# Issuing the x1 fetches of an output stage from ScalarE's DMA queue instead of SyncE's

**Trace summary.** The page is one execution under the profiler, slowest core; times in us unless marked ns, Lnnn a source line. Parts: engine busy times, 40 slices in busy tenths (PEclk is TensorE's granted clock), DMA queues, the critical chain, the costliest instruction groups (busy, mean ns, idle before and its releaser), DMA issues.

```text
span 2070.5 us, 67160 instructions
## 1 busy us (share of the span) xinstructions
PE 1752.0 (85%) x28601; PEld 868.1 (42%) x28602; DVE 1549.1 (75%) x2552; ACT 1210.2 (58%) x1220; POOL 868.5 (42%) x538
## 2 busy tenths in 40 slices
PE   3999999999999999999999999999999993333333
PEld 2555454545454545454545545455555541000000
DVE  3688787878787878777877878788888876566666
ACT  3466565555565556555564656566666654665666
POOL 4555454545454545555555545455555541000000
PEclk9999999999999999999999999999999995555555
DMA  7244444444444444444343444445333225999999
GB/s 169 84 125 124 124 124 124 124 125 124 124 121 107 120 123 120 125 123 125 111 131 100 130 118 124 124 124 135 84 84 84 54 87 180 402 261 386 418 422 249
DMA packets 100620, 318.11 MB, mean 154 GB/s; under 512 B 11584, under 2 KB 45376, under 8 KB 87040
## 3 DMA queue, kind: packets, MB, share of 16 engines
q1 hardware_dynamic: 100352, 313.90, 51.6%
HBM read 191.69 MB, written 122.16 MB: 152 GB/s over the span
## 4 chain that ended last, share of the span: by engine, by line
PE 80%; DMA 9%; SPq 4%; issue 4%; DVE 2%; ACT 1%; POOL 0%; DVEq 0%; ACTq 0%; POOLq 0%
PE conv L487 74%; DMA MK<-mask_dram 8%; PE sums L511 3%; SPq L430 2%; PE conv L572 1%; PE stat L500 1%; SPq L416 1%; SPq L424 1%; DMA XA<-in_x 1%; DVE Y L986 0%; DVE F L986 0%; DMA MB<-mask_dram 0%; DVE S L986 0%; ACT F L680 0%; ACT S L690 0%
## 5 line engine op out<-in xcount | busy, mean ns | idle before, releaser
L487 PE MATMUL conv<-XH,wst 64*64 64x496 f16 (+3 forms) x18432 | 1069.9, 381 | 3.1 <-DVE wst L916 2.6
L487 PEld LDWEIGHTS conv<-XH,wst 64*64 64x64 f16 x18432 | 538.8, 108 | 519.5 <-issue 73.0
L732 POOL TENSOR_TENSOR X<-X,H 128x1024 f32<-128x1024 f32 x128 | 360.9, 2819 | 655.4 <-DVE H L843 655.4
L487 PE MATMUL conv<-XL,wst 64*64 64x496 f16 (+3 forms) x9216 | 546.2, 378 | 0.1
L607 ACT ACTIVATE F<-conv,both 128x1024 f32<-128x1024 f32 x128 | 154.1, 1204 | 379.1 <-PE conv L487 379.1
L487 PEld LDWEIGHTS conv<-XL,wst 64*64 64x64 f16 x9216 | 265.6, 107 | 220.2 <-issue 1.8
L617 ACT ACTIVATE S<-conv,both 128x1024 f32<-128x1024 f32 x128 | 154.1, 1204 | 312.0 <-PE conv L487 307.2
L572 PE MATMUL conv<-MK,spread 128*128 128x512 bf16 x255 | 120.4, 626 | 201.2 <-DVE MK L975 200.6
L859 DVE SCALAR_TENSOR_TENSOR Y<-MB,Y 128x1024 f32<-128x1024 bf16 x128 | 285.9, 2268 | 1.1 <-DMA MB<-mask_dram 1.1
L723 POOL TENSOR_TENSOR XL<-XN,XH 128x1024 f16<-128x1024 f32 x128 | 261.1, 2065 | 14.9 <-ACT XH L599 14.9
L739 POOL TENSOR_TENSOR pw<-ve,power 128x4 f32<-128x4 f32 x67 | 131.2, 1958 | 174.2 <-DVE ve L827 174.2
(11 more groups left out here) (110 smaller groups left out, 1336.2 us busy)
## 6 DMA issues: line engine op xcount, KB each, us to landing
X<-in_x SPq DMA_DIRECT2D x128, 512.0 KB, 6.6
x_dram<-X SPq DMA_DIRECT2D x52, 1024.0 KB, 5.4
X<-x_dram SPq DMA_DIRECT2D x46, 1024.0 KB, 9.4
XA<-in_x SPq DMA_DIRECT2D x128, 256.0 KB, 7.6
MB<-mask_dram SPq DMA_DIRECT2D x128, 256.0 KB, 4.1
out_dram<-Y SPq DMA_DIRECT2D x64, 512.0 KB, 7.0
out_dram<-F SPq DMA_DIRECT2D x32, 512.0 KB, 7.0
out_dram<-S SPq DMA_DIRECT2D x32, 512.0 KB, 7.1
```

What stands on the lines that cost most here:

```text
L487: last = mm(square(to)[:, top:bottom, left:right], wst[rows_of(from_half), TAPS * wpart + tap, outs], source.rearrange("p (a b) -> p a b", ...
L732: nc.gpsimd.tensor_tensor(at, at, pixels(H, h), ALU.add).then_inc(s["x1_ready"], 1)
```

**Starting point.**

- time, median of 3: 2060.43 us (2056.56 to 2063.56)
- the profiled execution: 2072.32 us, its span 2070.5 us
- PE, DVE, ACT, POOL busy: 85%, 75%, 58%, 42% of the span
- DMA transfers of the output stage: 64 x 1 MB put, 46 x 1 MB of x1 fetched, 64 x 8 KB of masks

**Computes.**

```python
# x: (4 sequences x 64 steps, 64 channels, 32, 32), f32
x = x + _L0_conv_ref(_gn(x), conv_w, conv_b, h0)   # x1: group norm, 3x3 conv, gated recurrence over the steps
x = x + _L1_conv_ref(_gn(x))                       # group norm, then a masked batch norm

def _L1_conv_ref(x):                               # mean and var run over all images and unmasked pixels
    m = x.sum(axis=1) != 0
    ...
    inv = 1.0 / jnp.sqrt(var + EPS)
    out = jnp.where(m[:, None], x * inv[None, :, None, None], x)
    ...                                            # pixel (0, 0) apart
```

**Change tried.** SyncE no longer issues the x1 fetches. ScalarE issues the one that refills a place of X as soon as VectorE has read that place (`t_done`), right after its own last addition for the group that was read. The same 46 fetches go into the same places. One of ScalarE's three rounds of twelve groups is written out instead of looped.

```diff
-            def fetch_x1(p):
-                if not p.exists():
-                    return
-                again = p.i is not None or p.plus >= RESIDENT + EARLY + BACK
-                last = p + -(BACK if again else RESIDENT + EARLY)
-                wait_all((s["t_done"], last.value(TILES, TILES)))
-                sp.dma_start(x1_group(p).rearrange("p k x -> p (k x)"), step_of(x1_dram, group_at(p)))\
-                    .then_inc(back_in[(p + -(RESIDENT + EARLY)).slot(RESIDENT)], 16)
...
             for n in range(RESIDENT + EARLY):
                 fetch_masks(At(None, n + 3))
-                if n < RESIDENT:
-                    fetch_x1(At(None, RESIDENT + EARLY + n))
                 put(At(None, n))
...
                     fetch_masks(p + 3)
-                    fetch_x1(p + (BACK - 1))
                     put(p)
...
+            def refill(freed):
+
+                if is_early(freed) or not freed.exists():
+                    return
+                p = freed + (RESIDENT + EARLY if is_resident(freed) else BACK)
+                if not p.exists():
+                    return
+                wait(act, s["t_done"], freed.value(TILES, TILES))
+                act.dma_start(x1_group(p).rearrange("p k x -> p (k x)"), step_of(x1_dram, group_at(p)))\
+                    .then_inc(back_in[(p + -(RESIDENT + EARLY)).slot(RESIDENT)], 16)
+
             for n in range(RESIDENT + EARLY + 1):
                 gain(At(None, n))
                 add_mean(At(None, n - 1))
-            with act.Fori(0, 3) as i:
+                refill(At(None, n - 1))
+            with act.Fori(0, 2) as i:
                 for q in range(BACK):
                     p = At(i, RESIDENT + EARLY + 1 + q, times=BACK)
                     gain(p)
                     add_mean(p + -1)
-            for n in range(RESIDENT + EARLY + 1 + 3 * BACK, GROUPS):
+                    refill(p + -1)
+            for n in range(RESIDENT + EARLY + 1 + 2 * BACK, GROUPS):
                 gain(At(None, n))
                 add_mean(At(None, n - 1))
+                refill(At(None, n - 1))
```

More of the change, by code:

```diff
@@ L449, in _ @@
                 fetch_masks(At(None, n + 3))
-                fetch_x1(At(None, n + BACK - 1))
                 put(At(None, n))
```

**Outcome.** Run time went up by 1.2%.

The changed kernel took 2087.07 us (median, 2086.87 to 2088.32), the kernel before 2061.99 us (2056.56 to 2065.20): a ratio of 1.0118, 95% interval 1.0091 to 1.0146. The change costs 25 us. The profiled execution of the kernel before (2072.32 us) is longer than all of its timed runs here and that of the changed one (2088.32 us) is not, so the two traces show 16 us of the 25.

The account below looks back on a forecast made before the run. Transfers were taken to set the pace in the output stage, the last 320 us; gains of 7 us, 7 us and 4 us summed to 18 us less, 2042 us, range 2014 to 2064.

Parts of the forecast that it names:

- put, mask and x1 are taken one after the other in the one queue: Output stage, around 1870 us: SyncE's queue is the chain; x1 taken out lets fetch and put overlap from the start.
- The first twelve groups: Output stage, about 12 groups: from 5.6 us brought to 5.0 us each, 7 us won.
- the later groups already run near 422 GB/s and nothing happens there: Later groups of the output stage, at 5.0 us each near 422 GB/s: no change expected.
- the slow stretch just after the groups that refill nothing wins 7 us: About 7 groups just after the six that refill nothing: from 6.0 us brought to 5.0 us each, 7 us won.
- some x1 may slip into the stretch of puts alone: Six groups of the output stage that refill nothing: some x1 may move there, an estimate of 4 us won.
- ScalarE's issues of 0.43 us fit in its idle time: ScalarE in the output stage: one issue of 0.43 us a group fits, as it is busy 26.67 of 40 us.
- The way to the other side that was named: x1 beside puts delays each mask 2.5 us: 0.8 us a group over 34 groups, 28 us, about 2074 us; slower 0.15.
- the gain of 14 us that was set against it: Output stage: 14 us won elsewhere, set against the 28 us that delayed masks would cost.

**Why the prediction was wrong.**

The forecast was 18 us faster, 2042 us; it became 25 us slower, 2087.07 against 2061.99 us.

The main cause is the second queue with x1 in it as whole fetches of 1 MB (rows of 8 KB). Then the DMA engines no longer carry a put and an x1 evenly side by side. From 1845 to 2015 us, where both are under way x1 gets 1.22 times the bytes of the puts (1.00 before), is through early, although it has twelve groups of time, and leaves 29 us of 170 with puts alone (10 before); x1 and puts together move 368 GB/s instead of 398. Cutting each x1 fetch in two transfers of 512 KB, and nothing else, brought the ratio to 0.98, the puts alone to 5 us and the time to 2065.44 us, 0.9977 of the kernel before (0.9935 to 1.0018): the whole loss. ScalarE's issues, doubled there, and its written-out round, kept there, are ruled out by the same run.

That whole fetches in the second queue cost the time is shown by these edits; that they do so by running ahead of the puts is what the traces suggest, and not shown. Most of the lost rate stands where both are under way (375 GB/s, 408 before) and less where the puts are alone (329 GB/s). Whether the size of the rows or that of the transfers sets the share was not separated, since that edit halves both.

Step by step (a group's time is that from one group's last addition on ScalarE to the next group's):

- That put, mask and x1 are taken one after the other in the one queue, so that a queue of its own for x1 lets fetch and put overlap from the start: this is the step that failed. They overlapped already. In the kernel before, x1 and puts were both under way in 44 of the 50 us from 1750 on and in all 40 us from 1960 on, with about equal bytes; only in the slow stretch from 1840 on, from which the step was read, was it 15 of 40 us. The second queue lets x1 run ahead instead: in the changed kernel it is 34 of 50 us and 26 of 40, with x1 at 1.4 times the puts' bytes. The first twelve groups, which were to go from 5.6 to 5.0 us (7 us won), went from 5.25 to 5.77 us (6.3 us lost); from 5.25 down to 5.0 us there were only 3 us to win. The Trainium skill, "DMA: Bandwidth & Descriptors", section "Issuing engines are not separate DMA queues", says that transfers issued from several engines end up on the same 16 DMA engines and interleave, and that issuing from several saves only the time of issuing. The measured ratio of 1.0118 agrees as far as no bandwidth was won; that it could cost 25 us comes from these runs.
- That the later groups already run near 422 GB/s and nothing happens there: wrong. An even sharing that one queue had there was lost: 422 became 367 GB/s, and the 27 groups from 28 to 55 went from 5.05 to 5.57 us, 14.1 us lost.
- That the slow stretch just after the groups that refill nothing wins 7 us: about right in these two traces. It rose from 327 to 384 GB/s, and the groups from 20 to 28 took 45.7 us instead of 50.2, 4.4 us won. But the profiled execution of the kernel before took 2072.32 us, 10 more than the median, so that the timed runs may have less to win there; and the losses on both sides were larger.
- That some x1 may slip into the stretch of puts alone, 4 us won: a term without a source. The six groups there refill nothing, so no fetch is issued in between in either kernel (none from 1799 to 1840 us before, none from 1796 to 1833 us in the changed one). From group 12 to 20 the time grew by 1.4 us. The 4.2 us that such a group was said to take came from a count of instructions in a window of 25 us; the eight took 4.5 us on average in the kernel before.
- That ScalarE's issues of 0.43 us fit in its idle time: right. They take 0.34 us, and with twice as many of them the kernel took 2065.44 us. With four times as many ScalarE did wait for them, 2075.21 us.
- The way to the other side that was named, masks delayed by 2.5 us, 2074 us: near in what happened, and not the cause. Masks were used 2 us later (9.9 us after their issue instead of 7.8), groups came in bursts of three, and of the gain of 14 us that was set against it only the 4.4 us of the slow stretch came. But with masks fetched five groups ahead the changed kernel took 2074.92 us and the kernel before 2048.21 us: masks ahead help both by 12 to 14 us, and the loss of 27 us stays, then as waits for puts to land.
- The earlier issue of x1, the other half of the change, has no part in it: with x1 earlier in the old queue the kernel took 2062.13 us, 0.9999 of the kernel before (0.9965 to 1.0033).

What the prediction could have seen: a DMA share near 1.0 with 422 GB/s in the late stretch and 217 to 392 elsewhere says that the rate depends on the mix of transfers, and that any change in how they are served can move the good stretch as well as the bad one. It counted only the bad ones.

Left open: why the rate falls when x1 runs ahead; why one queue runs at 422 GB/s in one stretch and at 327 in another with the same transfers in the same order (taking turns isn't the whole reason, since with masks fetched five groups ahead both kinds were under way in 34 of the 40 us from 1840 on, at 318 GB/s); and why halves of x1 in that one queue hold it at 314 to 329 GB/s from 1840 to 2000 us (the kernel took 2115.98 us).

**What to carry to other kernels.**

Where the DMA engines are busy all the time, moving a prefetch with plenty of slack to a queue of its own can let it run ahead of the transfers that end the groups; look at the bytes of each kind while both are under way, not at the DMA share, which stayed at about 1 between 422 and 367 GB/s. If two queues are used, try the transfer with the slack cut to the size of the one that is urgent (here 2087 to 2065 us, which is only the time of one queue again), and count the issues that this adds. The one kernel here that gained kept one queue and fetched its masks five groups ahead instead of three: 2048.21 us, 0.9947 of the kernel before (0.9918 to 0.9977). Price a change of queue on the stretch that runs well, too.

**What the runs showed of the hardware.**

- Puts alone can run at half the rate. In the last groups of the kernel before (2040 to 2060 us), where nothing else is under way, the puts of 64 partitions each move 221 GB/s, and a packet of 4 KB takes 272 ns on average; beside x1 at 1960 to 1982 us it takes 159 ns, and both together move 422 GB/s. The Trainium skill, "SBUF — State Buffer", section "Door 1: The DMA port swizzle", says that partitions 0 to 63 reach 8 of the 16 ports, with a limit of about 218 GB/s against 436 for all 128. The 221 GB/s agree. But in the changed kernel with masks fetched five groups ahead, puts alone moved 402 GB/s in 32 of the 170 us from 1845 on, so it isn't a limit of puts as such; what decides between the two wasn't tried.
- The x1 fetches, cut in two, cost 48 us where they share one queue with the puts (2067.86 to 2115.98 us); in a queue of their own the same cut gained 22 us (2087.07 to 2065.44 us, or 1.0118 to 0.9977 of the kernel before). Here the size of a transfer can't be judged apart from the queue that it is in.
